# Routing moved to the front of an attention and expert kernel, with three expert quanta between the first maxima

### What is the reference?

```python
xn = layernorm(x)                         # B=4, T=1024, C=256
attn = softmax(causal(rope(xn@Wq) @ rope(xn@Wk).T * 64**-0.5)) @ (xn@Wv)   # 16 heads of 64
attn = attn @ Wo + bo
# experts: E=32, each picks its top K=8 tokens of the sequence
probs = softmax(xn @ gate_w.T + gate_b, axis=tokens)
vals, idx = top_k(probs per expert, 8)
merged = einsum('bked,bke->bed', xn[idx], vals)       # one row per expert
o = concat(gelu(concat(merged,1) @ w1[e]), 1) @ w2[e]  # w1: 257x1024, w2: 1025x256 per expert
ffn = scatter_add(idx, vals * o)
return x + attn + ffn
```

### What does the change do?

Routing is made first: VectorE takes logits, top 8, gates and the merged rows ahead of the first maxima; GpSimd no longer takes part in the gates, except for a copy kept for the end, and TensorE merges the halves of the gates by matmuls with scaled identities. The first three quanta (layer 1 of experts 0 to 5) stand between the maxima of pair 0; the other 29 stand in steps 0 to 28. The maxima of later pairs are taken in another order, the last one now ahead of the scores of its step, and the last two reductions of a pair's maxima become one. The core of the diff:

```diff
-PARTS = 7
+PART = {2: (0, 0), 4: (0, 1), 3: (1, 0), 5: (1, 1), 6: (1, 2)}
...
-STEP_OF = QUANTUM
+FIRST_QUANTA = QUANTA[:3]
+LATER_STEPS = range(len(QUANTA) - len(FIRST_QUANTA))
+STEP_OF = dict(zip(QUANTA[len(FIRST_QUANTA):], LATER_STEPS))
...
-NEXT_MAX = {0: [], 1: [(0, 0), (0, 1), (1, 0)], 2: [(1, 1), (2, 0), (2, 1)], 3: [(3, 0), (3, 1), (4, 0)], 4: [(4, 1)]}
+NEXT_MAX = {0: [], 1: [(0, 0), (0, 1), (2, 0)], 2: [(2, 1), (3, 0), (3, 1)], 3: [(4, 0), (4, 1), (1, 0)], 4: [(1, 1)]}
...
-        items = [None] + items
+        items = items[:1] + [None] + items[1:]
...
-            pool.wait_ge(ex_done, 1)
-            pool.tensor_tensor(L, L, Ls, ALU.mult).then_inc(masked, 1)
...
-            pool.wait_ge(w_half, 1)
-            for u in range(2):
-                op = pool.tensor_tensor(halves(W)[:, :, u, :], halves(Lr)[:, :, u, :], halves(Ls)[:, :, 1 - u, :], ALU.add)
-            op.then_inc(w_ready, 1)
...
+            scaled_logits(0)
             act.activation(table_use[:, :], one[:, 0:1], ACT.Exp)
+            scaled_logits(1)
+
+            act.wait_ge(route, 2)
+            act.activation(Lx, L, ACT.Exp, bias=nmax[:, :], accum_out=total[:, :]).then_inc(ex_done, 1)
+            high(("k", 0, 0))
+            weights_high(("qk", 1))
+            again(("k", 0, 0))
+            keep_values(("v", 0, 0))
+            keep_values(("v", 0, 6))
+            act.wait_ge(w_lo, 3)
+            load_weights(("qk", 2))
+            keep_values(("v", 0, 2))
+            high(("q", 0, 0))
+            again(("q", 0, 0))
+            keep_values(("v", 0, 4))
+            high(("k", 0, 1))
+            again(("k", 0, 1))
+            act.wait_ge(w_ready, 1)
+            act.activation(halves(Lr)[:, :, 0, :], halves(W)[:, :, 0, :], ACT.Copy, scale=half_gate[:, 0:1])
+            act.activation(halves(Ls)[:, :, 0, :], halves(W)[:, :, 1, :], ACT.Copy, scale=half_gate[:, 1:2]).then_inc(w_half, 1)
             for h in range(2):
                 d = head(1 - h)
                 act.activation(K2[d, 1, h, :].rearrange("p (t n) -> p t n", t=NT), one[d, :].unsqueeze(1).to_broadcast([DH, NT, P128]),
                                ACT.Copy).then_inc(ones_made, 1)
-            load_weights(("qk", 2))
-
+            act.wait_ge(moe_read, 1)
+            act.activation(gh[:, 0, :], gh[:, 0, :], ACT.Gelu).then_inc(gelu_done, 1)
...
-                    if (m, h) == (4, 1):
+                    if (m, h) == ((1, 0) if pair else (4, 1)):
 
                         dve.wait_ge(shared_read, SHARED[x] + 1)
-                        dve.tensor_tensor(parts[:, :, 3:4], parts[:, :, 3:4], parts[:, :, 6:7], ALU.min).then_inc(part_min, 1)
-                        dve.wait_ge(part_min, pair + 1)
-                        dve.tensor_tensor(nm[:, :].rearrange("p (h r) -> p h r", h=2)[:, :, 2:4], parts[:, :, 2:4],
-                                          parts[:, :, 4:6], ALU.min).then_inc(nm_done, 1)
+                        dve.tensor_reduce(nm[:, :].rearrange("p (h r) -> p h r", h=2)[:, :, 2:4], parts[:, :, :, :], AX_X,
+                                          ALU.min).then_inc(nm_done, 1)
                 elif x[0] == "shift":
                     pair = x[1]
...
+                dve.wait_ge(route, 6)
+                dve.tensor_tensor(scaled_ident[:, :, :], ident[:, 0:E].unsqueeze(1).to_broadcast([P128, 2, E]),
+                                  half_gate[:, :].unsqueeze(2).to_broadcast([P128, 2, E]), ALU.mult).then_inc(route, 1)
+
+            def gates():
+
+                dve.tensor_tensor(W, Lx, Ls, ALU.mult).then_inc(w_ready, 1)
...
+            natural_logits(0)
             rope(("k", 0, 0))
-            natural_logits(0)
             natural_logits(1)
             largest()
-            rope(("q", 0, 0))
             choose()
-            rope(("k", 0, 1))
-            low(("k", 0, 0))
             dve.wait_ge(const_made, 2)
             gate_scale()
-            low(("k", 0, 1))
-            dve.wait_ge(mask_made, 2)
-            for x in FIRST_SHARED[:10]:
-                shared(x)
-
+            gates()
+            rope(("q", 0, 0))
+            rope(("k", 0, 1))
             dve.wait_ge(gates_turned, 1)
-            dve.tensor_copy(hm[:, 0, 0:2, :, :].rearrange("p a b e -> p (a b e)"), pX[:, 0:NT * E]).then_inc(gates_read, 1)
-            dve.wait_ge(q_low, 1)
-            shared(("shift", 0))
-            rope(("k", 1, 0))
+            dve.tensor_copy(hm[:, 0, 0:2, :, :].rearrange("p a b e -> p (a b e)"), pM[:, 0:NT * E]).then_inc(gates_read, 1)
+            low(("k", 0, 0))
 
             dve.wait_ge(mg_done, 1)
-            dve.tensor_copy(mg, pX[:, 0:C]).then_inc(mg_kept, 1)
+            dve.tensor_copy(mg, pM[:, 0:C]).then_inc(mg_kept, 1)
             dve.wait_ge(merged, 1)
-            dve.tensor_copy(mT[:, :, :].rearrange("p k e -> p (k e)"), pX[:, 0:KT * E]).then_inc(merged_read, 1)
+            dve.tensor_copy(mT[:, :, :].rearrange("p k e -> p (k e)"), pM[:, 0:KT * E]).then_inc(merged_read, 1)
             dve.wait_ge(merged_read, 1)
             dve.wait_ge(const_made, 4)
             experts_operand(0)
             experts_operand(1)
+            dve.wait_ge(mask_made, 2)
+            for x in FIRST_SHARED[:4]:
+                shared(x)
+            low(("k", 0, 1))
+            experts_operand(2)
+            dve.wait_ge(const_loaded, CONSTS * 16)
+            experts_hidden(0)
+            experts_operand(3)
+            for x in FIRST_SHARED[4:10]:
+                shared(x)
+            dve.wait_ge(q_low, 1)
+            shared(("shift", 0))
+            rope(("k", 1, 0))
+            experts_operand(4)
...
             pe.wait_ge(ident_made, 2)
-            warm(28, pO)
+            warm(40, pO)
             turn_input(0)
             turn_input(1)
+            logits(0)
             fill(FIRST_FILLS[0])
-            logits(0)
             logits(1)
-            for f in FIRST_FILLS[1:]:
+            for f in FIRST_FILLS[1:6]:
                 fill(f)
-            pe.wait_ge(mask_made, 2)
-            for x in FIRST_SHARED[:10]:
-                shared(x)
-
-            pe.wait_ge(cos_done, FIRST_ROPES)
+
             pe.wait_ge(w_ready, 1)
+            pe.wait_ge(route, 7)
+            gates = W[0:E, :].rearrange("p (t u r) -> p t u r", t=NT, u=2)
             for t in range(NT):
-                mm = pe.transpose(pX[:, t * E:(t + 1) * E], W[0:E, t * P128:(t + 1) * P128], ident[0:E, 0:E])
+                pe.matmul(pM[:, t * E:(t + 1) * E], W[0:E, t * P128:(t + 1) * P128], scaled_ident[0:E, 0, :], start=True, stop=False)
+                for u in range(2):
+                    mm = pe.matmul(pM[u * OWN:(u + 1) * OWN, t * E:(t + 1) * E], gates[:, t, 1 - u, :], scaled_ident[0:E, 1, :],
+                                   start=False, stop=True)
             mm.then_inc(gates_turned, 1)
-            shared(("shift", 0))
+            fill(FIRST_FILLS[6])
 
             pe.wait_ge(gates_read, 1)
             for t in range(NT):
                 j = t % 4
-                mm = pe.matmul(pX[j * E:(j + 1) * E, 0:C], WT[:, t, :], xn[:, t, :], start=(t < 4), stop=(t >= 4))
+                mm = pe.matmul(pM[j * E:(j + 1) * E, 0:C], WT[:, t, :], xn[:, t, :], start=(t < 4), stop=(t >= 4))
             mm.then_inc(mg_done, 1)
+            fill(FIRST_FILLS[7])
+            pe.wait_ge(mg_kept, 1)
+            pe.wait_ge(quarters_made, 3)
+            for k in range(KT):
+                mm = pe.matmul(pM[:, k * E:(k + 1) * E], mg[:, k * P128:(k + 1) * P128], quarters[:, :], start=True, stop=True)
+            mm.then_inc(merged, 1)
+            pe.wait_ge(cos_done, FIRST_ROPES)
+            for x in FIRST_SHARED[:2]:
+                shared(x)
+            quantum(FIRST_QUANTA[0], 0)
+            quantum(FIRST_QUANTA[0], 1)
+            for x in FIRST_SHARED[2:4]:
+                shared(x)
+            quantum(FIRST_QUANTA[1], 0)
+            quantum(FIRST_QUANTA[1], 1)
+            for x in FIRST_SHARED[4:10]:
+                shared(x)
+            quantum(FIRST_QUANTA[2], 0)
+            quantum(FIRST_QUANTA[2], 1)
+            shared(("shift", 0))
             for s, (P, g) in enumerate(STEPS):
```

More of the change, by code:

```diff
@@ L117 @@
     TURN_AT[STEPS[_s - _early]] = _G
-GELU_AT = {STEPS[STEP_OF[1, G, 1] + 1]: G for G in range(GROUPS)}
+GELU_AT = {STEPS[STEP_OF[1, G, 1] + 1]: G for G in range(1, GROUPS)}
 PART_PAIRS = PAIRS - 2
 FIRST_SHARED = [("max", 0, m, h) for m in range(SETS) for h in range(2)] + [("shift", 0)]
-NEXT_MAX = {0: [], 1: [(0, 0), (0, 1), (1, 0)], 2: [(1, 1), (2, 0), (2, 1)], 3: [(3, 0), (3, 1), (4, 0)], 4: [(4, 1)]}
+NEXT_MAX = {0: [], 1: [(0, 0), (0, 1), (2, 0)], 2: [(2, 1), (3, 0), (3, 1)], 3: [(4, 0), (4, 1), (1, 0)], 4: [(1, 1)]}
 def shared_of(P, g):
@@ L200, in attend @@
         nm = sb("nm", [P128, P128])
-        parts = sb("parts", [P128, 2, PARTS])
+        parts = sb("parts", [P128, 2, 2, 3])
         PT = sb("PT", [P128, PTS, 2, BANK])
@@ L211, in attend @@
         W = L
+        Lx = OT[:, 0:2, :].rearrange("p a q -> p (a q)")
```

(29 more changed lines are left out.)

### Where does the old version spend its time?

How to read it: one execution, slowest core, us unless ns; L and a number is a source line. 1 busy time by engine, 2 the same in 40 slices (tenths; PEclk the granted TensorE clock), 3 DMA queues, 4 the chain that set the end, 5 groups by cost and what they waited for, 6 DMA issues and landing times.

```text
span 341.2 us, 6333 instructions; the slowest of 8 cores (337.0 to 341.2 us)
## 1 busy us (share of the span) xinstructions
PE 287.2 (84%) x2332; PEld 191.9 (56%) x2332; DVE 252.8 (74%) x464; ACT 166.4 (49%) x232; POOL 169.4 (50%) x136
## 2 busy tenths in 40 slices
PE   8498189769799979979878988998999889849995
PEld 8487145347456645646446644674466446625883
DVE  0969987575858788985988589759885778793755
ACT  4587604462755365551557138625753645324320
POOL 5138906633633385435633584348533835390760
PEclk9789658797979999999999999999999999996999
DMA  7649502589989999999997999999999891100001
GB/s 160 209 111 284 193 0 63 184 282 278 269 277 256 294 292 261 305 337 323 341 334 240 328 328 291 307 294 333 291 302 305 301 307 61 45 1 2 0 2 61
DMA packets 13422, 75.52 MB, mean 221 GB/s; under 512 B 1744, under 2 KB 2896, under 8 KB 5072
## 3 DMA queue, kind: packets, MB, share of 16 engines
q1 hardware_dynamic: 11232, 70.00, 65.3%
q10 hardware_dynamic: 2160, 5.11, 4.8%
HBM read 74.58 MB, written 0.52 MB: 220 GB/s over the span
## 4 chain that ended last, share of the span: by engine, by line
PE 47%; DVE 29%; DMA 11%; issue 6%; ACT 5%; POOL 1%; ACTq 0%; DVEq 0%
PE pX L1129 10%; DMA ring<-in_w 9%; PE pO L1144 6%; PE pM L1082 6%; PE pB L1056 5%; PE pF L1031 5%; DVE K L350 4%; DVE pM L773 4%; PE pF L1019 4%; PE pA L1056 3%; DVE rcp L850 2%; DMA xn<-in_xp 2%; DVE hm L800 2%; PE pF L1182 2%; DVE Q L350 2%
## 5 line engine op out<-in xcount | busy, mean ns | idle before, releaser
L463 POOL TENSOR_TENSOR acc<-acc,PT 128x896 f32<-128x896 f32 (+6 forms) x56 | 77.2, 1378 | 101.6 <-ACT PT L559 99.4
L773 DVE CUSTOM_DVE_ANT_0 pM<-pM,mask 128x256 f32<-128x256 f32 (+1 forms) x58 | 32.4, 559 | 28.8 <-PE pM L1082 28.7
L441 POOL TENSOR_TENSOR swap<-swap,sin 128x512 f32<-128x512 f32 x23 | 29.5, 1281 | 46.2 <-DVE swap L753 46.2
L1082 PE MATMUL pM<-K,Q 128*128 128x256 f32 (+1 forms) x101 | 35.6, 400 | 19.3 <-issue 5.9
L559 ACT ACTIVATE PT<-pA 128x1024 f32<-128x1024 f32 (+1 forms) x16 | 14.7, 917 | 56.5 <-PE pA L1061 51.6
L1031 PE MATMUL pF<-xT,wqk 128*128 128x512 f32 x132 | 37.0, 417 | 4.0 <-DVE hm L800 4.0
L1082 PEld LDWEIGHTS pM<-K,Q 128*128 128x128 f32 x101 | 17.9, 202 | 30.2 <-issue 14.7
L559 ACT ACTIVATE PT<-pB 128x1024 f32<-128x1024 f32 (+1 forms) x16 | 14.7, 919 | 40.3 <-PE pB L1061 40.3
L1129 PE MATMUL pX<-ring,hm 128*32 128x256 f32 x512 | 31.2, 382 | 3.2 <-DVE gh L818 1.7
L444 POOL TENSOR_TENSOR rot<-rot,swap 128x512 f32<-128x512 f32 x23 | 32.8, 1426 | 1.8
L1129 PE MATMUL pX<-ring,mq 128*32 128x256 f32 x512 | 32.3, 393 | 1.5 <-DMA ring<-in_w 1.5
(11 more groups left out here) (184 smaller groups left out, 534.1 us busy)
## 6 DMA issues: line engine op xcount, KB each, us to landing
ring<-in_w SPq DMA_DIRECT2D x64, 1024.0 KB, 9.3
qk_raw<-in_wqk ACTq DMA_DIRECT2D x7, 256.0 KB, 6.7
v_raw<-in_wv ACTq DMA_DIRECT2D x4, 256.0 KB, 6.9
xn<-in_wo ACTq DMA_DIRECT2D x1, 1024.0 KB, 12.3
xn<-in_xp SPq DMA_DIRECT2D x1, 512.0 KB, 7.8
xn<-in_xp ACTq DMA_DIRECT2D x1, 512.0 KB, 7.9
cos<-in_rot_cos SPq DMA_DIRECT2D x1, 512.0 KB, 8.5
sin<-in_rot_sin SPq DMA_DIRECT2D x1, 512.0 KB, 9.6
```

The costliest lines, as they stand in the source:

```text
L441: pool.tensor_tensor(turned, turned, table(sin, f), ALU.mult).then_inc(sin_done, 1)
L463: pool.tensor_tensor(a, a, exps_of(P, g)[:, :, at:at + tile_width(j)], ALU.add).then_inc(acc_done, 1)
L773: op = dve.tensor_tensor_reduce(scores, scores, mask[:, BANK - w:BANK], -1.0, -USED, ALU.add, ALU.min, dst)
L1082: mm = pe.matmul(bank[:, at:at + w], Q1[:, pair % 2, h, i * P128:(i + 1) * P128], K1[:, pair % 2, h, k0:k0 + w], start=True, stop=True)
```

### What were the times without the change?

| what | value |
| --- | --- |
| median of 3 runs | 343.76 us |
| profiled execution, its own time | 343.06 us |
| its span (slowest core, core 6) | 341.2 us |
| spans of the 8 cores | 337.0 to 341.2 us |
| granted TensorE clock, means of the cores | 0.937 to 0.947 |
| busy: PE, DVE, ACT, POOL | 84%, 74%, 49%, 50% |
| chain of waits, by engine | PE 47%, DVE 29%, DMA 11%, issue 6%, ACT 5% |
| HBM read | 74.58 MB, 220 GB/s over the span |
| a later quantum of the same 32 matmuls, from 105.97 us | 1.93 us |
| PE waiting for ring loads, in all | 2.7 us in 2 waits |

### Did it help?

The edit cost 1.8% of the run time.

The changed kernel takes 348.45 us (median of 4, 347.05 to 349.82) against 343.71 us for the kernel before: ratio 1.0176, 95% interval [1.0134, 1.0219]. The ratios in this document compare fast runs alone (in other runs the cores of one die get a lower clock), so they are not the quotients of the medians beside them. By the medians the changed kernel is 4.7 us slower, by the ratio about 6 us. The profiled execution spans 345.3 us on its slowest core (core 3) and 336.2 us on its fastest.

A forecast was written before the change was run, and what follows sets the result against it. Ahead of step 0 VectorE and waits between engines were taken to bound the kernel, in the steps TensorE's order with VectorE's results on it. The sum 343.8 + 4 - 3.5 - 6 = 338.3 us gave a forecast of 338.5, range 332 to 345.

The forecast's parts named there:

- a gap of 5.71 us: Among the first maxima before step 0: TensorE's gap holds some 5 us of quanta and routing; step 0 about 4 us later.
- The three quanta: Moved ahead of step 0: 3.13 us each at the low clock, about 9 us together, partly held by TensorE's gap.
- not a term: Ring loads start about 12 us earlier, but count for nothing in the sum, as TensorE waits little for them.
- Three steps near the end: Each loses a quantum of 1.9 us; TensorE is busy 16.17 of 20 us, so 3.5 of 5.8 us come back.
- The new order of maxima: At the shifts of later pairs: one VectorE reduction goes, last maximum ahead of scores; 1 us for six pairs, 6 us.
- The strongest way to the other side: Opening takes all 9 us, VectorE also doing GpSimd's gate product; later steps return 5; 348 us. Slower by over 0.3%: chance 0.18.

### Why was the prediction wrong?

The forecast was 338.5 us, faster; the kernel became slower by a ratio of 1.0176. The main cause is the routing made first. With the routing first and the new order of maxima, but no quantum moved, the kernel took 1.0141 times the time of the one before; with the new order alone it took 0.9956. Between these, the routing costs 1.86% or 6.4 us (give or take some 3 us), and step 0 starts 6.4 us later (57.5 against 51.1 us on the median core).

- The forecast let a gap of 5.71 us, in which TensorE waited among the first maxima, take some 5 us of the quanta and the routing, so that step 0 came about 4 us later. This step failed. Step 0 came 10.2 us later: 6.4 us by the routing, 3.8 us by the three quanta. TensorE's idle time between its warm-up and step 0 fell by only 1.1 us (9.0 to 7.9, mean of the cores), although the gap itself went: it had been a wait for VectorE, which was at work throughout and reached the first maxima only at 40.9 us, and other waits took its place. And TensorE's work grew by 11.0 us (26.1 to 37.1), where the forecast had counted 9. The forecast priced the quanta only and took the routing as work moved from one place to another. It was not the same work. Before, VectorE and GpSimd formed the gates while TensorE ran fills and maxima, and TensorE then needed 8 transposes (1.06 us). Now TensorE combines the halves in 24 fp32 matmuls, which took 5.3 us on the median core and 7.4 us on the three cores where all of them ran at half clock, with VectorE idle for 8.2 us beside them on the slowest core. With 16 of the 24 left out, step 0 came 3.9 us and the time 4.0 us earlier. The diff showed the 24 matmuls, and the forecast had no term for them.
- The rest of the routing's cost was not separated with such care. TensorE waits 2.52 us for a copy that ScalarE has behind other work, and the fill behind the gates runs at half clock (2.93 us instead of 1.60). With the copy moved ahead, step 0 came 4.4 us earlier, but the time of that run was too uncertain to count it.
- The three quanta were priced at about 9 us, of which the gap would take some. Their cost in the opening was 3.8 us, less than forecast: two ran at full clock in 1.93 us. That ring loads were "not a term" was wrong in the small: four slots hold two quanta, on the slowest core the last load for the third was on its way for 9.5 us, and TensorE waited 1.13 us for it (three of the eight cores had such a wait, 0.3 us on the mean of all). The loads also did not start 12 us earlier, as forecast, but 8: the first quantum ran at 47.3 instead of 55.6 us. With two quanta ahead instead of three, step 0 came 1.6 us earlier.
- Three steps near the end that lose a quantum were to give back 3.5 us. They did not: with the quanta moved ahead, pairs 5 to 7 together took 98.9 us, and with none ahead 98.1. Pair 6, which lost two quanta, became 2.1 us shorter, but pair 5 became 1.1 and pair 7 1.8 us longer. TensorE waited for VectorE in place of the quanta (idle in pairs 5 and 6 for 12.4 us against 7.8 on the mean core), and the granted clock was lower behind these waits: 0.88 against 0.92 in pair 6 and 0.92 against 0.99 in pair 7, where the first scores took 2.05 us instead of 1.17. The forecast had read the idle time there as room; it was VectorE's time. No run tests this by itself. What came back for the quanta came in pairs 0 to 4 (4.7 us), of which 2.8 us in pair 0 at a higher clock (0.92 against 0.86); why the clock was higher there is open.
- The new order of maxima was to give 1 us for each of six pairs. The waits at the shifts did go, from 10.9 to 2.0 us. The gain was mis-sized because of a new wait: in pair 0 the new order takes the maxima of the score set 3 a step earlier, before their keys are ready, and TensorE waits 4.4 us and then runs a quantum at the lower clock. The order alone gave 1.5 us, with an interval that just reaches none; with pair 0 left as it was it gave 5.6 us (ratio 0.9835, interval 0.9726 to 0.9944), near the 6 forecast. That nearness is in part luck: TensorE's idle time from pair 1 on fell by less than half of the 10.9 us (29.4 to 24.8 us), as other waits for VectorE grew.
- The strongest way to the other side, an opening 9 us longer that ends at 348 us, came close: the opening was 10.2 us longer and the time 348.45 us. It was given too little weight, and the agreement is partly luck, as its reason was another: VectorE's gate product took only 1.2 us, while TensorE's gates took 5.3 to 7.4.

### What carries over to other kernels?

When work is moved to the front of a kernel, write down each engine's queue up to the first step and add up the engine that ends it: a stage that is hidden at one place is in full view at another, and an engine freed there buys nothing if another has to wait. A reordering that removes a wait at the end of each round has to be followed through its first round, where operands are still being made. A ring of four slots prefetches two quanta of two loads each; the third cannot end before a load's full latency after the slots of the first are read. And work taken out of a step gives time back only if its engine was what the step waited for: here the quanta taken out near the end left waits for VectorE.

### What did the runs show of the hardware?

- Small fp32 matmuls are dear beside transposes. At a granted clock of 0.50, eight transposes of 32x128 took 1.06 us, and eight matmuls of the same shape with a scaled identity 3.62 us (1.97 us at 1.00). The Trainium skill, TensorE: Matmul & The Clock Gate, Terms, says that the transpose mode is four times faster for FP32; the trace agrees roughly, with 3.4.
- The granted clock is 2.4 GHz at 1.00 and 1.2 GHz at 0.50. On core 3 of the changed kernel it stayed at 1.00 through the 2.5 us without matmuls before 29.7 us, and fell while TensorE was busy again (0.62, then 0.50). With ScalarE's copy moved ahead, and that wait gone, it fell in spite of that (1.00 from 28.5 to 31.0 us, 0.50 from 32.3 us on core 0), during 24 small matmuls that kept TensorE busy without a gap.
- VectorE ran the two low parts of the first keys in 1.39 us with GpSimd idle (at 51.1 us of the changed kernel), and the same two in 3.40 us while GpSimd worked beside it (at 37.5 us of the kernel before). The Trainium skill, GPSIMD Engine Reference, Specifications, says that GpSimd shares its SBUF interfaces with VectorE, with contention for VectorE instructions that have two SBUF inputs; the trace agrees. So the change did relieve VectorE, which was not what held the opening any more.
